# A graph network on one core: one scatter of edge counts under way at a time, in place of up to eight

## The chip, the cores and the metric

The kernel runs on one core of one Trainium2 chip. The metric is the device time of one execution in microseconds. Before the change it is 4290.07 us, the median of three runs (4288.07, 4290.07 and 4296.16).

## The reference

Four graph layers run one after the other over the same graph of 3125 nodes (256 features each) and 50,000 directed edges, sorted by target node. After each one its result is added to the nodes and normalised over the features.

```
x = layernorm(x + L0(x))   # x @ w_self + segment_sum(edge_weight * x[src], dst) @ w_neigh + bias
x = layernorm(x + L1(x))   # attention, 8 heads of 32: scores of src, dst and edge features, softmax per dst
x = layernorm(x + L2(x))   # GCN (degree-normalised sum), then two attention layers of 4 heads of 64
x = layernorm(x + L3(x))   # three GIN layers: (h + segment_sum(h[src], dst)) through two 256x256 products
```

What matters here: the GCN and the three GIN layers need, for every node, the plain sum of its neighbours' rows. With a matrix A that holds the number of edges from each source to each target, that sum is one dense product, A times the node rows. A is the same in all four.

## The kernel before, in words

The nodes lie in 25 tiles of 128 rows, the edges in 391 tiles of 128, which together with the target tiles make 416 steps.

**Layer 0** (to about 905 us in the profile). A loop over the steps multiplies, sums runs of equal targets on TensorE and adds the sums into four tables in HBM, `t_neigh`, by indirect DMAs that GpSimd issues (`l0_scatter`, L606). During that loop ScalarE also issues DMAs that clear the matrix A in HBM (`t_adj`, L1208, semaphore `adj_zero`), and VectorE and ScalarE count the equal edges and work out each one's cell.

**The counts.** `adjacency` (L621 to L629) writes A: 391 indirect DMAs on GpSimd, one for an edge tile, each of 128 fp16 counts (one a partition) to 128 cells of `t_adj` in HBM. Its loop is the only code that the diff touches. DMA j tells of its landing on semaphore j mod 8 of the list `(moved + gath)`, 16 steps a DMA, and `written(j)` (L347) is the pair of semaphore and value that says that DMA j has landed. L696 then waits until the last of all eight have landed, and L697 is a memset of one column in `early_sb`, which tells VectorE (`early_one`, waited for at L2158) and also ends the use of `early_sb`, where the scatters' indices lay.

**Behind it on GpSimd**, in the order of its instruction stream: `gathers(0, ...)` (L651), 416 indirect DMAs that fetch the source rows of attention layer 1, 1 KB a partition; `carry_ends("gcn")`; `gathers_x`, 416 for the next attention layer (L691); `gathers(2, ...)`, 416 more (L651). The buffers hold 96 tiles. The first gathers wait for `table0`, the node rows in HBM. In layer 1 only the first 64 tiles may be fetched early: before the ninth group of eight, `looked_up` (L661 to L665) waits until all edge scores of layer 1 are done (`sc_dv`), because the buffers hold their operands till then.

**Beside it**, on the other engines, after layer 0: `first_layer_nodes` (L802 and L811 on TensorE, L2119 on VectorE, L1390 on ScalarE) loads the four tables, does the node products of layer 0, the norm and the products of layer 1, and writes `table0`. Then `look_up(0, 8)` scores all steps in 104 quarters of four steps (L873, L881, L891 and L902 on TensorE, L1886 to L1913 on VectorE), a short softmax part follows, and `add_up(0, ...)` multiplies the gathered rows, step by step, by one-hot matrices (L981), with the sum into `accum` on VectorE (L2053). `add_up` is paced by the slower of the gathers and its own engines. The two later attention layers repeat the pattern with 192 and 96 tiles fetched early.

**Who reads `t_adj`.** SyncE waits at L540 and L544 for all the semaphores above; its reads of A begin with the GCN layer, behind `add_up(0)`.

Of the kernel before, what the change touches and what calls it, by code (L numbers as in the profile page):

```python
# [49 lines left out]
NACC = 4  # L50
# [18 lines left out]
def build(nc, a):  # L69

    with ExitStack() as ctx:
# [264 lines left out]
        def count(name, n):  # L336

            return done(name), stage[name][1] + n
# [8 lines left out]
        def written(j):  # L347

            u = j % (2 * NACC)
            return (moved + gath)[u], 16 * (L0K if u < NACC else 0) + 16 * (j // (2 * NACC) + 1)  # L350
# [233 lines left out]
        def _(pool):  # L584
# [36 lines left out]
            def adjacency():  # L621

                pool.wait_ge(*count("adj_zero", 16 * CLEAR * NG))
                pool.wait_ge(*count("counts", 1))
                for j in range(EDGES_T):
                    if j >= 2 * NACC:
                        pool.wait_ge(*written(j - 2 * NACC))
                    pool.indirect_dma_start(t_adj, bass.IndirectOffsetOnAxis(ap=adj_x[:, j:j + 1], axis=0), counts[:, j:j + 1],  # L628
                                            None).then_inc((moved + gath)[j % (2 * NACC)], 16)  # L629

# [48 lines left out]
            def gathers_x():  # L679
# [3 lines left out]
                for n in range(S // HU):  # L683
                    if n >= RG[1] // HU:
                        pool.wait_ge(msg_ready, S + HU * n - RG[1] + HU)
                    for c in (2 * n, 2 * n + 1):
# [3 lines left out]
                        for u in range(c % 2 * GU, c % 2 * GU + GU):  # L690
                            pool.indirect_dma_start(x_rows[n % (RG[1] // HU)][:, u, :], None, table[1],  # L691
                                                    bass.IndirectOffsetOnAxis(ap=src_x[:, n * HU + u:n * HU + u + 1], axis=0)).then_inc(gath[c % NACC], 16)

            adjacency()
            for u in range(2 * NACC):
                pool.wait_ge((moved + gath)[u], counts_at[u])  # L696
# [1658 lines left out]
```

## Time and profile before

| what | us |
|---|---|
| median of three runs | 4290.07 |
| span of the one profiled execution | 5597.1 |
| layer 0's scatters, first to last start | 63.5 to 905.3 |
| the scatters of counts, first to last start | 909.9 to 1437.7 |
| first gather of layer 1, first gather after `looked_up` | 1532.69, 2019.38 |
| GpSimd busy, over the span | 2329.1 (42%) |
| TensorE matmuls busy, over the span | 3296.1 (59%) |

The page gives the span of the profiled execution and no other time for it, so the span stands for its own time. It is 1307.0 us above the median of the runs; the page of the profile doesn't say why. Times in the profile are from the span's start. Busy time of GpSimd (POOL) in an indirect DMA is its own work on it; the landing of the data is told by a semaphore and has no row.

### The profile page before, as it was taken

The page shows a single profiled execution, that of the slowest core. Times are in us where ns is not written, and L with a number is a line of the kernel's source. Part 1 is how long each engine was busy: PE and PEld are TensorE (multiplying, and loading weights), DVE is VectorE, ACT ScalarE, POOL GpSimd, SP SyncE. Part 2 cuts the span into 40 slices and gives each one's busy share as a digit, 9 for nine tenths or more (in the row PEclk, how much of TensorE's full clock was granted, in tenths as well). Part 3 has the DMA queues.
Part 4 walks back from the last instruction along what each step waited for, and adds up shares of the span by engine and source line. Part 5 has one row for each costly group of instructions (what it writes and reads, how often), then busy time and mean ns, then how long its engine had stood idle before and what let it go on. Part 6 is the DMA issues. An engine that isn't in the chain of part 4 may idle for free. (4 is left out here: it accounts for less than half of the span.)

```text
span 5597.1 us, 67496 instructions
## 1 busy us (share of the span) xinstructions
PE 3296.1 (59%) x16088; PEld 2121.1 (38%) x16089; DVE 2608.5 (47%) x6268; ACT 1784.1 (32%) x3811; POOL 2329.1 (42%) x2110
## 2 busy tenths in 40 slices
PE   5566663111459965446702655671745565999998
PEld 4444442100337742223701522340623333444454
DVE  7666772010249884447201744680654458021213
ACT  3444441000349953334200133460033346020212
POOL 5777887777230046662174065306046640000000
PEclk7887886555679977667755866895866676999999
DMA  8988885100245532232512500004622231313131
GB/s 223 182 181 177 151 138 127 51 22 0 78 121 149 148 97 86 84 88 91 184 33 63 145 22 21 12 14 131 189 61 86 86 112 60 104 61 104 60 106 40
DMA packets 413937, 543.83 MB, mean 97 GB/s; under 512 B 139432, under 2 KB 303361, under 8 KB 413363
## 3 DMA queue, kind: packets, MB, share of 16 engines
q1 hardware_dynamic: 250806, 305.92, 19.5%
q0 software_dynamic: 126368, 178.93, 15.5%
q10 hardware_dynamic: 36573, 56.91, 2.9%
q8 instruction: 62, 1.02, 0.1%
q14 instruction: 128, 1.05, 0.1%
HBM read 404.03 MB, written 141.04 MB: 97 GB/s over the span
## 5 line engine op out<-in xcount | busy, mean ns | idle before, releaser
L981 PE MATMUL ps<-shared_sb,onehot 128*128 128x264 f32 (+1 forms) x1600 | 597.6, 491 | 381.2 <-issue 238.1
L2053 DVE TENSOR_TENSOR accum<-accum,ps 128x264 f32 (+1 forms) x1248 | 530.8, 425 | 528.1 <-issue 341.8
L606 POOL DMA_INDIRECT t_neigh<-resid_sb,idx_b x416 | 655.9, 1577 | 217.8 <-issue 99.5
L1289 ACT ACTIVATE onehot<-iota,drel 128x128 f32<-128x128 f32 x1248 | 381.7, 388 | 1057.2 <-PE ps L904 697.3
L1040 PE MATMUL ps<-score_sb,shared_sb 128*128 128x512 f16 (+1 forms) x3150 | 641.7, 364 | 17.8 <-DVE shared_sb L2082 17.7
L651 POOL DMA_INDIRECT score_sb<-table,idx_a x192 | 200.1, 1042 | 920.4 <-issue 459.6
L981 PEld LDWEIGHTS ps<-shared_sb,onehot 128*128 128x128 f32 x1600 | 315.2, 229 | 664.5 <-issue 596.7
L771 PE MATMUL ps<-score_sb,onehot 128*128 x832 | 299.8, 523 | 330.7 <-DVE onehot L1737 323.0
L651 POOL DMA_INDIRECT shared_sb<-table,idx_a x384 | 363.0, 945 | 240.1 <-ACT idx_a L1272 129.5
L628 POOL DMA_INDIRECT t_adj<-counts,early_sb x391 | 410.0, 1049 | 122.0 <-issue 122.0
L638 POOL TENSOR_SCALAR onehot<-iota,carry_d 98x512 bf16<-98x512 f32 x28 | 43.6, 1562 | 976.8 <-PE ps L1057 814.0
L1040 PEld LDWEIGHTS ps<-score_sb,shared_sb 128*128 128x128 bf16 x3150 | 309.1, 99 | 339.1 <-issue 11.4
L691 POOL DMA_INDIRECT resid_sb<-table,src_x x224 | 212.3, 948 | 360.2 <-DVE shared_sb L2039 243.0
L771 PEld LDWEIGHTS ps<-score_sb,onehot 128*128 128x128 f32 x832 | 205.2, 258 | 408.3 <-issue 371.5
L881 PE MATMUL ps<-not_lo,lo_hot 128*128 128x400 bf16 x416 | 135.9, 367 | 306.1 <-DVE score_sb L1886 151.5
L1886 DVE TENSOR_REDUCE score_sb<-ps 128x400 f32 x208 | 119.6, 575 | 337.2 <-remote 263.1
L651 POOL DMA_INDIRECT resid_sb<-table,idx_a x192 | 181.5, 945 | 191.9 <-DMA t_resid<-resid_sb 92.4
L2119 DVE TENSOR_TENSOR resid_sb<-resid_sb,ps 128x256 f32<-128x256 f32 x50 | 20.7, 421 | 504.9 <-remote 397.7
L2039 DVE TENSOR_TENSOR shared_sb<-shared_sb,ps 128x256 f32<-128x256 f32 x512 | 212.8, 416 | 84.2 <-issue 60.0
L902 PE MATMUL ps<-score_sb,onehot 128*128 x832 | 226.1, 416 | 39.8 <-DVE score_sb L1908 23.9
L2291 DVE TENSOR_TENSOR accum<-accum,ps 128x1024 f32<-128x1024 f32 (+1 forms) x21 | 23.2, 1107 | 484.2 <-PE ps L1057 483.9
L1187 ACT ACTIVATE resid_sb<-ps 128x1024 f32<-128x1024 f32 x104 | 106.4, 1023 | 436.1 <-PE ps L780 243.1
(390 smaller groups left out, 6578.7 us busy)
## 6 DMA issues: line engine op xcount, KB each, us to landing
score_sb<-t_adj SPq DMA_DIRECT2D x105, 640.0 KB, 3.9
accum<-t_hot SPq DMA_DIRECT2D x208, 256.0 KB
accum<-t_drel SPq DMA_DIRECT2D x208, 128.0 KB
shared_sb<-t_key SPq DMA_DIRECT2D x104, 256.0 KB
t_hot<-shared_sb SPq DMA_DIRECT2D x104, 256.0 KB
t_adj<-accum ACTq DMA_DIRECT2D x70, 320.0 KB
shared_sb<-t_adj SPq DMA_DIRECT2D x35, 640.0 KB, 9.3
t_neigh<-accum ACTq DMA_DIRECT2D x4, 3328.0 KB
```

The lines of the kernel that those rows point to most:

```text
L606: pool.indirect_dma_start(t_neigh[u], bass.IndirectOffsetOnAxis(ap=idx_b[:, q * L0H + u:q * L0H + u + 1], axis=0), msg[:, q * L0H + u, :], ...
L628: pool.indirect_dma_start(t_adj, bass.IndirectOffsetOnAxis(ap=adj_x[:, j:j + 1], axis=0), counts[:, j:j + 1], None).then_inc((moved + gath ...
L651: pool.indirect_dma_start(around[g][at][:, u, 0:w], None, tab, bass.IndirectOffsetOnAxis(ap=idx_a[:, at * HU + u:at * HU + u + 1], axis=0) ...
L691: pool.indirect_dma_start(x_rows[n % (RG[1] // HU)][:, u, :], None, table[1], bass.IndirectOffsetOnAxis(ap=src_x[:, n * HU + u:n * HU + u ...
L771: mm = pe.matmul(ps[:, 2 * h + u // 2, (u % 2) * D:(u % 2) * D + D], hot_t0[:, h, u * P:(u + 1) * P], hrows[:, bass.ds(at[u], 1), 0:D], st ...
L881: pe.matmul(ps[:, b if k == 0 else q % 2, 0:n_to * NT * H], lo_hot[:, q, :], not_lo[:, to, :].unsqueeze(2).to_broadcast([P, n_to, H, NT]), ...
L902: mm = pe.matmul(ps[:, 4 + j, 0:GW], hot, hrows[:, bass.ds(at[q * QU + j], 1), :], start=True, stop=True)
L981: pe.matmul(ps[:, RING[(HU * h + u) % len(RING)], 0:w], onehot[:, h % 2 * HU + u, :], around[g][place(g, i, h)][:, u, 0:w], start=True, st ...
L1040: mm = pe.matmul(ps[:, 2 * (i % 3) + f, 0:w], h_gin[:, t, m, f * P:(f + 1) * P], ring["gin"][:, at % HOLD, c, 0:w], start=(t == 0 and m == ...
L1289: last = act.activation(onehot[:, h % 2 * HU + u, :], iota[:, 0:P], ACT.Abs, bias=drel[:, bass.ds(step + u, 1)], scale=-1.0)
L2039: dve.tensor_tensor(v, of_src, now_w[:, u, 0:H].unsqueeze(2).to_broadcast([P, H, D // H]), ALU.mult).then_inc(msg_ready, 1)
L2053: dve.tensor_tensor(to, to, bank.unsqueeze(1), ALU.add).then_inc(step_acc, 1)
```

## The change

In `adjacency`, the wait before scatter j is for scatter j - 1 (from the second scatter on), where it was for scatter j - 8 (from the ninth on). The number of scatters, their data, their semaphores and the final waits stay as they are.

```diff
                 for j in range(EDGES_T):
-                    if j >= 2 * NACC:
-                        pool.wait_ge(*written(j - 2 * NACC))
+                    if j >= 1:
+                        pool.wait_ge(*written(j - 1))
                     pool.indirect_dma_start(t_adj, bass.IndirectOffsetOnAxis(ap=adj_x[:, j:j + 1], axis=0), counts[:, j:j + 1],
                                             None).then_inc((moved + gath)[j % (2 * NACC)], 16)
```

## Rows read from the trace of the kernel before

**Rows 1.** The page, busy tenths in 40 slices of 140 us each.
```profile
PE   5566663111459965446702655671745565999998
POOL 5777887777230046662174065306046640000000
```
**Rows 2.** Line 628 alone: duration min/median/max in ns, first and last start.
```profile
L628 POOL DMA_INDIRECT t_adj<-counts,early_sb x391: 954/959/7867, 909.9 to 1437.7; - x196
```
**Rows 3.** GpSimd's groups: busy and mean ns, idle before them and its releasers.
```profile
L606 POOL DMA_INDIRECT t_neigh<-resid_sb,idx_b x416 | 655.9, 1577 | 217.8 <-issue 99.5 <-DMA t_neigh<-resid_sb,idx_b 80.7 <-DMA t_neigh<-accum 30.3
L628 POOL DMA_INDIRECT t_adj<-counts,early_sb x391 | 410.0, 1049 | 122.0 <-issue 122.0
L651 POOL DMA_INDIRECT shared_sb<-table,idx_a x384 | 363.0, 945 | 240.1 <-ACT idx_a L1272 129.5 <-issue 110.6
```
**Rows 4.** Timeline of GpSimd: start, duration, instruction [idle before <-releaser].
```profile
1431.53 0.96 POOL L628 DMA_INDIRECT t_adj<-counts,early_sb  x1 [0.30 <-issue]
1432.80 1.07 POOL L628 DMA_INDIRECT t_adj<-counts,early_sb  x1 [0.30 <-issue]
...
1437.68 1.10 POOL L628 DMA_INDIRECT t_adj<-counts,early_sb  x1 [0.30 <-issue]
1440.17 0.11 POOL L697 MEMSET early_sb<- 128x8 f32 x1 [1.39 <-DMA t_adj<-counts,early_sb]
1532.69 1.01 POOL L651 DMA_INDIRECT resid_sb<-table,idx_a  x1 [92.41 <-DMA t_resid<-resid_sb]
```
**Rows 5.** GpSimd later: the 64th gather, and the first after `looked_up`.
```profile
1612.74 0.95 POOL L651 DMA_INDIRECT early_sb<-table,idx_a  x1 [0.30 <-issue]
2019.38 3.62 POOL L651 DMA_INDIRECT score_sb<-table,idx_a  x1 [405.69 <-issue]
```
**Rows 6.** The whole core by windows: length, then each engine's busy time, clock, DMA.
```profile
core 0: us, PE busy (x) PEld busy (x) DVE busy (x) ACT busy (x) POOL busy (x), PEclk, DMA share, GB/s
1514.00:2015.00 501.00, 414.00 (x2694) 321.99 (x2691) 372.02 (x464) 384.96 (x413) 60.55 (x64) 0.91 0.56 145
2019.00:2640.00 621.00, 329.69 (x912) 181.85 (x912) 346.84 (x937) 213.45 (x613) 354.47 (x354) 0.71 0.29 85
2777.00:3187.00 410.00, 127.19 (x1755) 101.59 (x1755) 110.92 (x362) 0.68 (x3) 183.45 (x192) 0.64 0.32 86
2790.00:3013.00 223.00, 13.09 (x85) 7.88 (x85) 5.29 (x17) 0.00 (x0) 168.99 (x178) 0.50 0.14 33
3217.00:3709.00 492.00, 304.94 (x832) 153.92 (x832) 295.68 (x840) 196.11 (x552) 212.18 (x224) 0.76 0.07 15
3600.00:3700.00 100.00, 92.69 (x277) 41.05 (x276) 94.59 (x278) 65.79 (x185) 0.00 (x0) 1.00 0.00 1
3780.00:4063.00 283.00, 124.61 (x1768) 101.19 (x1768) 110.58 (x364) 1.21 (x5) 90.78 (x96) 0.71 0.54 155
4093.00:4655.00 562.00, 312.76 (x832) 173.57 (x832) 294.05 (x836) 201.39 (x591) 305.54 (x322) 0.71 0.29 87
```
**Rows 7.** Node products on VectorE and TensorE, during the scatters of counts and after.
```profile
917.46 11.62 PE L802 MATMUL ps<-weights,shared_sb 128*128 128x256 f32 x40 [30.45 <-DVE resid_sb L2119]
1130.09 0.42 DVE L2119 TENSOR_TENSOR resid_sb<-resid_sb,ps 128x256 f32<-128x256 f32 x1 [10.78 <-remote]
1479.01 4.75 PE L802 MATMUL ps<-weights,shared_sb 128*128 128x272 f32 x20
1488.98 5.06 PE L802 MATMUL ps<-weights,shared_sb 128*128 128x272 f32 x20
```
**Rows 8.** Windows of one line: L902 (eight matmuls a quarter), L2053 (one a step).
```profile
1800.00:1900.00 100.00, 52.38 (x200) 35.94 (x200) 1.00 0.57 148
3600.00:3700.00 100.00, 58.62 (x139) 1.00 0.00 1
```
**Rows 9.** Timelines of VectorE and GpSimd: an indirect DMA that waits for VectorE.
```profile
11.52 0.16 DVE L1628 CAST te_i<-ps 104x4 int32<-104x4 f32 x1 [3.38 <-PE ps L737]
12.01 1.18 POOL L595 DMA_INDIRECT shared_sb<-in_dst,te_i  x1 [9.21 <-DVE te_i L1628]
```
**Rows 10.** GpSimd in layer 0: one of the long waits for a landing.
```profile
859.23 1.54 POOL L606 DMA_INDIRECT t_neigh<-resid_sb,idx_b  x1 [6.98 <-DMA t_neigh<-resid_sb,idx_b]
```

## The prediction

> **What bounds the kernel now.** I read the busy tenths first. GpSimd is at 7 tenths or more through slices 7 to 9 while TensorE falls to 1: the scatters of counts run there, and little else does [rows 1]. Line 628 starts at 909.9 us and ends its starts at 1437.7; its group has 410.0 us busy and 122.0 idle for 391, so 1.36 us a scatter on average, 1.26 at the usual pace (0.96 of work and 0.30 between) [rows 2, 3]. With up to eight under way none of them waited for a landing: all 122.0 us of idle time are "issue" [rows 3].
>
> The timeline of GpSimd then gives the slack as the profile has it. After the last scatter the engine idles 92.41 us for `table0`, fetches 64 tiles till 1612.74, and idles 405.69 us until the scores of layer 1 are done, at 2019.38 [rows 4, 5]. By these rows the scatters could end some 498 us later for nothing.
>
> That reading must be held against the runs. The span is 5597.1 us, the median 4290.07: the profiled execution is 1307 us longer. The windows show where time of that size lies. While GpSimd issues indirect DMAs without a pause, the other engines crawl: in 2790 to 3013 TensorE did 85 matmuls, and in the rest of 2777 to 3187 it did 1670 in 187 us [rows 6]. A node product was followed 10.78 us later by its sum on VectorE while the scatters ran, and afterwards a group of five tiles took 10 us (1479.01 to 1488.98) [rows 7]. I put the 1307 us down to these stretches, stage by stage, each repriced at its own undisturbed pace:
>
> - Gathers take 1.25 us each (0.945 and 0.30) [rows 3]. The window 2019 to 2640 holds the last 352 of layer 1: 621 us against 440 and about 20 of end, 161 less. The last one holds 320: 562 against 420, 142 less [rows 6].
> - The lookups of the later layers need 1768 matmuls at 8.9 a us (1670 in 187), 198 us: 410 and 283 become 198 each, 212 and 85 less [rows 6].
> - The middle `add_up` has nearly half of its tiles early and goes at 139 steps in 100 us [rows 8]: 299 for 492, 193 less [rows 6].
> - From the end of layer 0 (905.3) to the release at 2019.38, 1114 us. GpSimd's own work is 391 x 1.26 = 493, 12 for the start (the gap of 4.6 and 7 more in the first scatter, of 7867 ns), 64 x 1.25 = 80: 585 [rows 2, 3]. The others need about 150 for the node products (the first ten tiles took 11.62 us, 29 for 25; ten groups of 10; some loading) [rows 7], 416 for 104 quarters at 25 in 100 us [rows 8], 566. The later is 585: 529 less.
>
> The sum is 1322 us, against 1307. So in a timed execution, as I read it, GpSimd's scatters and gathers themselves bound this stretch, and the 498 us of slack is of the profiled execution alone.
>
> In a sentence apart: the Trainium skill (NOTIFIC — the notification-queue block, "Overflow: three behaviours, one of which stalls the engine") says that a full record queue may be set to stall the engine that writes to it. By that rule the crawl could belong to the profiling and the change would cost the timed runs its full price; if instead the crawl is the kernel's own, the rows above leave the change nearly free. No run shown here tells which; only the difference of 1307 us speaks for the first.
>
> **The change part by part.**
>
> The issue work stays: 391 indirect DMAs of the same size, no instruction added but the form of 390 waits. What is removed is the overlap of a scatter's landing with the next one's issue.
>
> The period of a lone scatter has one row: the last starts at 1437.68, and the memset that waits for its landing starts at 1440.17, 2.49 us on, of which the scatter's work is 1.10 [rows 4]. With the usual 0.96 that is 2.35. The waiter is now an indirect DMA and not a memset; one that waited for VectorE started 0.33 us after the end of its releaser (11.68 to 12.01) [rows 9], and part of that is in the memset's 1.39 already. I take 2.40. The change adds 2.40 - 1.26 = 1.14 us, 390 times: 445 us.
>
> The bounds of that period: from below 1.26, if a landing were over within the 0.30 between two; from above 7.4 under heavy traffic, since in layer 0 four scatters 1.84 us apart were under way and the wait was mostly over in that time (80.7 us of waits in all, a long one of 6.98) [rows 3, 10]. Those carry 1 KB a partition and add in HBM; ours carry 2 bytes. The last scatter, alone, is the nearest row. About 20 scatters run beside the loads of the four tables and some 160 beside the lookups, at a DMA share of 0.56 [rows 6]; I add 40 us for these, between nothing and 360 (2 us each).
>
> In sentences apart: the Trainium skill (DMA: Bandwidth & Descriptors, "Anatomy of one DMA — SWDGE (gpsimd) path") gives such a DMA a fixed cost of about 2.0 us, mostly the receipt from HBM. As an estimate by that page, 0.96 + 2.0 + 0.3 = 3.3 us a scatter would add 790 us; the row's 1.39 us after the scatter's work is against it.
>
> What is queued behind: GpSimd runs in order, so L697 and all 416 gathers of layer 1 move by the same amount, and VectorE's `early_one` with them; `add_up(0)` eats at 0.72 us a step (139 in 100) [rows 8] what comes at 1.25, so it hides nothing. SyncE's wait for the eight semaphores comes later anyway. Slack in the timed runs is 0 by the ledger (585 against 566); if the node products or lookups run slower than I priced, up to 100 us.
>
> Sum: 445 + 40 - 0 = 485 us on the 4290 of the runs: **4775 us**. Against the profile's own span the same change gives another figure: 910 + 391 x (1.36 + 1.14) + 40 puts the last scatter at about 1928, 64 gathers end at 2008, the release stood at 2019. So I expect the profiled span within 70 us of 5597.
>
> **The rivals.**
>
> *The cover holds (4300 us).* The timed runs have the profile's slack. For it: the rows of the slack are plain [rows 4, 5]. Against it: 1307 us would have no place. The time would be 4290 and about 0 to 25.
>
> *Faster (4210 us).* The crawl is the kernel's own and is lifted where GpSimd now pauses 1.4 us a scatter: the node products and `look_up(0)` finish earlier, and the gate is GpSimd itself. The release was at 2019; at 2.35 us and no traffic GpSimd has its 64 tiles at 918 + 390 x 2.35 + 80 = 1915, 104 us sooner, of which I take 80. It decides below (2019 - 80 - 918) / 390 = 2.62 us a scatter. For it: the crawl goes with GpSimd's issue in three places [rows 6, 7]. Against it: the same 1307 us.
>
> *Landings are slow (5080 us).* A lone landing costs 2 us more than the issue hides, or traffic of the lookups costs 2 us a scatter: 3.3 us, + 790. For it: the loaded rows of layer 0 [rows 10]. Against it: 1.39 us in the only lone row.
>
> *The wait is idle.* If a landing were over before the next scatter could start, nothing would change. The memset's 1.39 us excludes it [rows 4].
>
> **How the numbers follow.** Forecast 74%, cover holds 9%, faster 5%, slow landings 9%, something else 3%. The forecast's own range is from 4290 + 390 x 0.95 - 100 = 4560 (2.2 us a scatter, 100 us of slack) to 4290 + 445 + 200 = 4935; stretched towards the slow landings I give 4545 to 4970, which leaves out the two cases at 4300 and below and the slowest. A change under 0.2% (about 9 us) can't be told from none here. Faster by more: 5%. Within: 5%, a part of the case in which the cover holds. Slower: 90%.
>
> **What would show it.** In the new profile line 628 should start 2.4 to 2.6 us apart, with its idle time put down to its own DMA (about 1.4 us each, 550 in all), its last start at 1880 to 1980, and the idle 405.69 us before the gather behind `looked_up` nearly gone. TensorE in slices 7 to 12 should be busier, since GpSimd pauses. The span should hardly move though the time rises by over 10%. The prediction is wrong if the scatters are under 1.8 us apart, or if the time stays within 100 us of 4290 with the scatters at 2.4: then the ledger of the 1307 us is wrong and the slack was real.

## The result, and the profile after

The changed kernel takes 4964.36 us (median of four runs, 4954.72 to 4968.28), the kernel before 4290.94 (four runs, 4288.07 to 4296.16): 1.1562 times as long, 95% interval 1.1546 to 1.1579, or 673 us more. The forecast was 4775 in a range of 4545 to 4970, so the median lies 6 us inside its upper end.

The page of the changed kernel: span, then busy tenths, clock and DMA in 40 slices, here of 124 us.

```profile
span 4958.7 us, 67496 instructions
PE   5666665589980000056667869866687649999998
POOL 5777787522224343477772377753367720000000
DMA  9899888756650000033344661116633523223230
```

In the stretch where [rows 1] had TensorE at 1 (slices 7 to 9 there, some 980 to 1400 us), it is now at 8 and 9 (slices 8 to 11 here), and then at 0 for five slices: everything waits for GpSimd. The line's own rows, against [rows 2, 3]:

```profile
L628 POOL DMA_INDIRECT t_adj<-counts,early_sb x391: 957/957/7868, 915.0 to 2113.8; - x196
  DMA t_adj<-counts,early_sb: 795.5, 390
  issue: 3.2, 1
DMA to landing us min/median/max: 2.1/2.1/10.9
```

Each of 390 scatters now waits for a landing, 795.5 us in all, and first to last start is 1198.8 us instead of the 527.8 of [rows 2]. The last line counts a landing from the scatter's start: 2.1 us for at least half of them. The timeline of GpSimd shows two paces (start, duration, idle before it): beside the lookups, and alone, with the end of the row of scatters.

```profile
1120.84 0.96 POOL L628 DMA_INDIRECT t_adj<-counts,early_sb  x1 [3.66 <-DMA t_adj<-counts,early_sb]
1125.09 0.96 POOL L628 DMA_INDIRECT t_adj<-counts,early_sb  x1 [3.29 <-DMA t_adj<-counts,early_sb]
1129.30 0.96 POOL L628 DMA_INDIRECT t_adj<-counts,early_sb  x1 [3.26 <-DMA t_adj<-counts,early_sb]
...
1699.91 0.96 POOL L628 DMA_INDIRECT t_adj<-counts,early_sb  x1 [1.42 <-DMA t_adj<-counts,early_sb]
1702.31 0.96 POOL L628 DMA_INDIRECT t_adj<-counts,early_sb  x1 [1.44 <-DMA t_adj<-counts,early_sb]
...
2113.80 0.96 POOL L628 DMA_INDIRECT t_adj<-counts,early_sb  x1 [1.44 <-DMA t_adj<-counts,early_sb]
2116.14 0.11 POOL L697 MEMSET early_sb<- 128x8 f32 x1 [1.38 <-DMA t_adj<-counts,early_sb]
2117.10 1.00 POOL L651 DMA_INDIRECT resid_sb<-table,idx_a  x1 [0.85 <-issue]
```

Alone a scatter takes 2.40 us; beside the lookups 4.2. Behind the last one the 416 gathers follow without the stop of 405.69 us of [rows 5]. One engine that waited for all this is VectorE, before its memset behind `early_one`:

```profile
DVE score_sb L2159 <- POOL early_sb L697: 590.7, 1, 590.7
```

**The profile of before did not stand for the timed runs.** This profiled execution took as long as the timed ones (span 4958.7, its own time 4960.56), while that of before was 1307 us longer. I had the kernel before profiled once more, unchanged. Its expectation:

> The kernel before, unchanged, profiled once more. If its scatters make the profiled execution crawl, the span is again about 5600 us beside a time of 4290; if that was a matter of one execution, the span is some 15 us or less below its time of 4290, and the slack before the gather behind the release is then read from a profile that stands for the timed runs: theory A says 0 to 30 us.

Measured: 4300.45 us with a span of 4298.6. The crawl of [rows 6, 7] is gone. The second profile of the kernel before, its page:

```profile
span 4298.6 us, 67496 instructions
PE   5565666647888858666877985777866399899998
POOL 5777778777777687773177775254777100000000
```

Its line 628 alone:

```profile
L628 POOL DMA_INDIRECT t_adj<-counts,early_sb x391: 954/959/7871, 919.1 to 1427.1; - x196
```

And its timeline of GpSimd at the end of the scatters, at the place where the 405.69 us had stood, and at the last gather of layer 1:

```profile
1427.13 0.95 POOL L628 DMA_INDIRECT t_adj<-counts,early_sb  x1 [0.30 <-issue]
1433.18 0.11 POOL L697 MEMSET early_sb<- 128x8 f32 x1 [5.09 <-DMA t_adj<-counts,early_sb]
1434.14 1.00 POOL L651 DMA_INDIRECT resid_sb<-table,idx_a  x1 [0.85 <-issue]
...
1520.32 0.94 POOL L651 DMA_INDIRECT early_sb<-table,idx_a  x1 [0.30 <-issue]
1521.57 0.95 POOL L651 DMA_INDIRECT score_sb<-table,idx_a  x1 [0.31 <-issue]
...
1978.38 0.95 POOL L651 DMA_INDIRECT shared_sb<-table,idx_a  x1 [0.30 <-issue]
```

Between the 64th gather and the first behind `looked_up` there are only the usual 0.31 us: GpSimd bounds the stretch. By how much, VectorE's last instruction of the lookups tells, here and then in e3 (below), where GpSimd did wait for it and its gather started at 1489.98, 0.96 us after that instruction's end:

```profile
1512.90 1.29 DVE L1913 TENSOR_REDUCE score_sb<-score_sb 128x1088 f32 x1 [0.36 <-DVE score_sb L1908]
```

```profile
1487.73 1.29 DVE L1913 TENSOR_REDUCE score_sb<-score_sb 128x1088 f32 x1 [0.36 <-DVE score_sb L1908]
```

With the same 0.96 us the lookups would have let the gather start at about 1515 in the kernel before; it started at 1521.57, some 6 us later. From the first scatter to the last gather of layer 1 (2636.52 in the changed kernel, 1978.38 here) it is 1721.5 us after and 1059.3 before, 662 more; the two spans differ by 660. The row of scatters alone is 691 us longer (1198.8 against 508.0). Of that 29 come back by the last gather: 4 in the wait for the last landing and 25 in the gathers, which keep to their usual 1.25 us in the changed kernel. So the whole loss arises in GpSimd's scatters, and none of it is won back behind layer 1's gathers. The last gather of layer 1 in the changed kernel:

```profile
2636.52 0.95 POOL L651 DMA_INDIRECT shared_sb<-table,idx_a  x1 [0.30 <-issue]
```

### The profile page after: what moved, and what is told of

Its sections match the earlier page's. It is cut to its first block and busy times, and to the rows that moved or that the text cites. A ratio compares the mean times of both kernels' runs of the same rounds, so it can differ in the third digit from the quotient of the medians.

```text
span 4958.7 us, 67496 instructions
## 1 busy us (share of the span) xinstructions
PE 3243.0 (65%) x16088; PEld 2087.0 (42%) x16089; DVE 2591.4 (52%) x6268; ACT 1790.6 (36%) x3811; POOL 2315.3 (47%) x2110
## 5 line engine op out<-in xcount | busy, mean ns | idle before, releaser
L628 POOL DMA_INDIRECT t_adj<-counts,early_sb x391 | 404.2, 1034 | 798.6 <-DMA t_adj<-counts,early_sb 795.5
L981 PE MATMUL ps<-resid_sb,onehot 128*128 128x265 f32 (+1 forms) x384 | 150.5, 514 | 671.8 <-DVE resid_sb L2039 603.6
L2053 DVE TENSOR_TENSOR accum<-accum,ps 128x264 f32 (+1 forms) x1248 | 528.0, 423 | 11.2 <-PE ps L981 4.0
L771 PE MATMUL ps<-score_sb,onehot 128*128 x832 | 307.0, 533 | 326.6 <-DVE onehot L1737 326.4
L981 PEld LDWEIGHTS ps<-shared_sb,onehot 128*128 128x128 f32 x1600 | 300.6, 221 | 493.0 <-DVE shared_sb L2039 245.3
L981 PEld LDWEIGHTS ps<-resid_sb,onehot 128*128 128x128 f32 x384 | 78.6, 236 | 742.5 <-DVE resid_sb L2039 674.8
L1298 ACT ACTIVATE ps<-score_sb 128x64 f32<-128x64 f32 (+1 forms) x156 | 34.0, 218 | 702.6 <-DVE resid_sb L2039 618.6
L651 POOL DMA_INDIRECT score_sb<-table,idx_a x192 | 181.4, 945 | 223.8 <-DMA table<-score_sb 92.1
L780 PE MATMUL ps<-shared_sb,resid_sb 128*128 128x256 f32 x832 | 232.9, 430 | 2.2 <-issue 2.2
```

Of the source, the lines that this page charges most:

```text
L651: pool.indirect_dma_start(around[g][at][:, u, 0:w], None, tab, bass.IndirectOffsetOnAxis(ap=idx_a[:, at * HU + u:at * HU + u + 1], axis=0) ...
L771: mm = pe.matmul(ps[:, 2 * h + u // 2, (u % 2) * D:(u % 2) * D + D], hot_t0[:, h, u * P:(u + 1) * P], hrows[:, bass.ds(at[u], 1), 0:D], st ...
L780: mm = pe.matmul(ps[:, 4 + 2 * h + u // 2, (u % 2) * D:(u % 2) * D + D], eq[:, h * L0H + u, :], slots[:, h * L0H + u, 0:D], start=True, st ...
L981: pe.matmul(ps[:, RING[(HU * h + u) % len(RING)], 0:w], onehot[:, h % 2 * HU + u, :], around[g][place(g, i, h)][:, u, 0:w], start=True, st ...
L2053: dve.tensor_tensor(to, to, bank.unsqueeze(1), ALU.add).then_inc(step_acc, 1)
```

## The experiments

The times of e1 to e4 are medians of four or five executions, beside a kernel before at 4305.37 us (median of eight, 4296.12 to 4318.20); e5 to e8 have one timed execution each, beside one of before at 4298.57. Theory A: a landing costs 1.4 us beyond the scatter's work when alone and some 3.2 beside the lookups' traffic, and with k under way it is shared by k.

**e1, two under way.**

```diff
-                    if j >= 1:
-                        pool.wait_ge(*written(j - 1))
+                    if j >= 2:
+                        pool.wait_ge(*written(j - 2))
```

> Scatter j waits for scatter j - 2: two under way. Theory A (the price is the landing, 2.4 us a scatter alone and about 4.2 beside the lookups' DMA traffic, and it is shared by all that are under way): 2.1 us a scatter to about 1475 us, 1.26 after, last start at about 1630, so 1711 with the 64 gathers against 1495 to 1520 before; 4480 to 4510 us. Rival B (beside the lookups GpSimd itself is held up, on its way to SBUF, and only 1.4 us of each 4.2 is landing): 2.8 us a scatter beside the lookups, 4560 to 4620 us.

4542.59 us, ratio 1.0547 (1.0518 to 1.0577), 237 us over before. **e8, three under way** (`j >= 3`, `j - 3`):

> Scatter j waits for scatter j - 3. Theory A: 4.2 / 3 = 1.4 us beside the lookups, 0.14 over the issue pace on some 300 scatters, 40 us later on GpSimd, of which some cover takes a part: 4290 to 4335 us. Rival B: over 4450 us.

4445.20 us, 147 over. **e2, four under way** (`j >= 4`, `j - 4`):

> Scatter j waits for scatter j - 4. Theory A: 4.2 / 4 is under the issue pace of 1.26, so the scatters end as before: 4280 to 4310 us. Rival B: 2.8 us a scatter beside the lookups as with any number under way, over 4500 us. It also shows whether the profiled execution is as far above the timed ones as that of the kernel before (1307 us) or not at all, as with one under way.

4364.54 us, ratio 1.0133 (1.0105 to 1.0162), 59 over. Theory A was too cheap in all three: its ranges were 4480 to 4510, 4290 to 4335 and 4280 to 4310. The first two times lie nearer to rival B's (4560 to 4620, over 4450); only the third is far from it (over 4500). What rules B out are the periods: it had 2.8 us a scatter beside the lookups with any number under way, and each one more under way brings the period down. Line 628 alone, window 1100 to 1200 of each, beside the lookups (scatters in 100 us; clock; DMA share; GB/s), in the changed kernel, with two, three, four under way, and before:

```profile
1100.00:1200.00 100.00, 22.19 (x24) 1.00 0.63 145
```

```profile
1100.00:1200.00 100.00, 39.09 (x41) 1.00 0.67 142
```

```profile
1100.00:1200.00 100.00, 53.63 (x56) 1.00 0.68 140
```

```profile
1100.00:1200.00 100.00, 66.21 (x70) 1.00 0.69 135
```

```profile
1100.00:1200.00 100.00, 75.92 (x80) 1.00 0.70 137
```

With two under way and the DMA queues quiet, e1 is down at the issue pace (the whole core; GpSimd's 79 scatters in 100 us are 1.27 each):

```profile
1600.00:1700.00 100.00, 0.00 (x0) 0.00 (x0) 0.00 (x0) 0.00 (x0) 75.67 (x79) 0.50 0.02 0
```

Beside the lookups the periods are 4.2, 2.44, 1.79, 1.43 and 1.25 us. Times the number under way (one to four) that is 4.2, 4.9, 5.4 and 5.7: beside traffic a landing takes longer the more are under way, or varies so that the wait for the slowest counts. Why was not taken apart. None of the three reaches the kernel before, and even four lose 1.3%.

**e3, 196 scatters in place of 391, up to eight under way.** The other half of the adjacency stays empty.

```diff
-EDGES_T = (E + P - 1) // P
+EDGES_T = 196
```

> The kernel before with 196 scatters of counts in place of 391 (half the adjacency stays empty, so the later sums lack those edges), up to eight under way. Theory A (in timed runs the scatters have next to no slack, but the lookups end within 30 us of them): GpSimd is ready 246 us sooner, the release then waits for the lookups: 4260 to 4290 us. Rival C (the lookups are done long before, GpSimd alone bounds): about 4045 us. Rival D (the profile's 498 us of slack was real): 4290 us exactly as before, and a longer row of scatters would be free, which one scatter at a time already speaks against.

4277.94 us, ratio 0.994 (0.9919 to 0.9961): 27 us less. The slack has changed sides. In the profile of e3 GpSimd now idles before the gather behind `looked_up`, for the lookups:

```profile
1489.98 3.62 POOL L651 DMA_INDIRECT score_sb<-table,idx_a  x1 [223.90 <-issue]
```

The gather comes at 1489.98 against 1521.57, 32 us sooner. Only some 6 of them are GpSimd's lead over the lookups in the kernel before; the other 25 are lookups that end sooner (VectorE's last at 1487.73 against 1512.90) now that no scatters run beside their second half. Rivals C and D are out.

**e4, the same 196, one under way.**

> 196 scatters (the other half of the adjacency stays empty), one under way at a time. Theory A: by the profile of the changed kernel scatter 196 starts at 1642.5, 150 of them before the lookups are over, so GpSimd has its 64 tiles at about 1725 against 1495 to 1520: 4490 to 4515 us, about a third of the full price of 673 us, since most of it would be hidden by the lookups. Rival E (every scatter costs the same 1.72 us of the total, wherever it runs): half the price, about 4627 us.

4494.17 us, ratio 1.044 (1.0412 to 1.0469), 189 over before. Theory A's range (4490 to 4515) holds. Half of the scatters cost 28% of the loss: most of it is hidden by the lookups, and only what passes their end counts. Rival E, an even price, would have given some 340. Against e3, which has the same 196 scatters with up to eight under way, the wait costs 216 us, which is also far from 340.

**e5, no traffic beside most scatters.** SyncE starts the lookups' DMAs after the last landing.

```diff
+            for u in range(2 * NACC):
+                sp.wait_ge((moved + gath)[u], counts_at[u])
             score_rows(0)
```

> The changed kernel, and SyncE starts the lookups' DMAs only after the last scatter has landed, so most scatters run with no traffic beside them. Theory A: 2.40 us a scatter from about 1010 us on (4 to 5 us beside the loads of the tables before), last start at about 1895; the time itself is not the question, some 5100 us, since the lookups then come behind. If the long periods were due to the cells written or to how far the row of scatters has come, they would stay at 4.2 in their first third.

One execution: 5151.48 us. The last scatter starts at 1918.6, where 1895 was expected; the first starts at 927.8, 13 us later than in the changed kernel. The line alone in e5 (L630 there), where the changed kernel had 24 in 100 us and TensorE, VectorE and ScalarE at over 85%:

```profile
1100.00:1200.00 100.00, 39.98 (x42) 0.50 0.01 0
1200.00:1300.00 100.00, 39.62 (x43) 0.50 0.01 0
1300.00:1400.00 100.00, 40.10 (x42) 0.50 0.01 0
```

42 in 100 us is 2.4 us each, from the first hundred on: neither the cells nor the place in the row matter. But both the traffic and the engines' work were gone here. A short stretch of the same profile, before the lookups, has the one without the other. The whole core (TensorE, its weight loads, VectorE, ScalarE, GpSimd; clock; DMA share), and GpSimd in it:

```profile
998.00:1020.00 22.00, 22.00 (x120) 18.92 (x119) 11.09 (x38) 14.41 (x42) 9.09 (x10) 1.00 0.02 2
```

```profile
1012.41 0.96 POOL L630 DMA_INDIRECT t_adj<-counts,early_sb  x1 [1.44 <-DMA t_adj<-counts,early_sb]
1014.79 0.96 POOL L630 DMA_INDIRECT t_adj<-counts,early_sb  x1 [1.42 <-DMA t_adj<-counts,early_sb]
```

With TensorE busy all the time, VectorE half and ScalarE two thirds of it, but a DMA share of 0.02, the period is still 2.4 us. **e6** turns the other of the two up: one more DMA a quarter.

```diff
+                    sp.dma_start(t_more[bass.ds(4 * i + q, 1), :, :].rearrange("a p e -> p (a e)"), iota[:, :]).then_inc(done("more"), 16)
```

> The changed kernel with one more DMA in each of the 104 quarters of the lookups of layer 1: 256 KB from SBUF to an unused place in HBM. Theory A: the traffic beside the scatters sets their landing, so beside the lookups the period goes from 4.2 to 5 us or more, fewer are done by the time that the lookups end, and the time is 30 to 100 us above 4964. Rival B (GpSimd is held up by the other engines' work in SBUF): 4.2 us as before, the time within 20 us of 4964.

One execution: 5025.80 us, 61 over the changed kernel (the kernel before took 8 us more beside it than beside the changed kernel, so it may be 8 less). The line alone in e6 (L632 there), with the DMA share up from 0.63 to 0.76:

```profile
1100.00:1200.00 100.00, 18.93 (x20) 1.00 0.77 190
1200.00:1300.00 100.00, 18.41 (x20) 1.00 0.76 196
1300.00:1400.00 100.00, 19.15 (x20) 1.00 0.74 191
```

20 in 100 us is 5.0 each, with the lookups' compute no busier (1768 matmuls in 1100 to 1400 against 1898 in the changed kernel). So it is the traffic that makes a landing long, and the engines' compute alone does not. Which part of the traffic does it (the DMA engines, their queues, or HBM itself) no run tells apart.

## Why the prediction was right, point by point

**The period of a lone scatter.** Forecast 2.40 us from one row [rows 4]; measured 2.40 where the DMA queues are quiet. The 0.33 us of [rows 9] did not come on top: the idle time before the next scatter is 1.42 to 1.44 against the memset's 1.38 in the same profile.

**The ledger of the 1307 us and the slack.** Forecast: no slack in a timed execution, GpSimd ready at 585 us after the end of layer 0 and the lookups at 566. In the second profile of before layer 0 ends at 914.3 and the gather behind `looked_up` starts at 1521.57, 607 us later, with GpSimd idle for nothing but the 5.09 us of the last landing; the lookups would have let it start at about 1515, after 601. The distance was forecast at 19 us and is 6, and the step held: the change found no slack. The profile's own 498 us of slack [rows 4, 5] belonged to one execution. Had they been real, the change would have cost an estimated 164 us (662 less 498) and not 673.

The agreement of the whole ledger, 1322 us against 1307, is in part luck. Against the second profile its stages are off by more than their sum: from the end of layer 0 to the gather behind `looked_up` it takes 507 us less than the first (forecast 529), the middle `add_up` takes 349 us and not 299 (137 less in place of 193), while the stretches between the `add_up`s lose 257 and 119 us and not 212 and 85.

**What made the crawl.** Here the prediction was wrong in a side step. It tied the crawl to GpSimd's issuing without a pause, and so forecast a profiled span within 70 us of 5597. But in the second profile of before GpSimd issues at the same pace (75.92 us busy in 100) and TensorE is 89% busy beside it. None of the nine other profiles has it: each span is within 2 us of that execution's own time (e2, which issues nearly as densely, 4367.0 and 4368.80). The cause stays open. The ledger could do without the cause, since it priced each stage at the pace of an undisturbed stretch of the same trace. The sign that TensorE would be busier in slices 7 to 12 came true, but not since GpSimd pauses: the second profile of before has TensorE at 7 and 8 in that stretch as well.

By the Trainium skill (NOTIFIC — the notification-queue block, "Overflow: three behaviours, one of which stalls the engine") a full record queue can be set to stall the engine that writes to it. That such a crawl would belong to a profiled execution and not to the timed ones agrees with 4290 beside 5597; that records were the cause no run here shows.

**The term that was mis-sized: landings beside traffic.** Forecast 40 us, between 0 and 360. Measured: 1198.8 us from first to last start, less 390 x 2.40 = 936, is 263 (7 of it the long first scatter, which both kernels have). Of this 242 arise before 1475 us, when the lookups are over: 133 scatters ran there, 4.2 us apart at a DMA share of 0.62, so each cost 1.8 us more than alone. The prediction had some 180 of them and gave each 0.22 us. It weighed them by the nearest row in kind, the last scatter [rows 4], and that row was quiet only because of the crawl: the lookups, which normally run beside it, had not begun. In the second profile of before the same last landing is waited for 5.09 us, not 1.39. The only rows of landings under traffic were those of layer 0 [rows 3, 10].

Three signs of the prediction fail by this term: the scatters were to start 2.4 to 2.6 us apart throughout, with 550 us of waits (795.5 measured) and the last start at 1880 to 1980 (2113.8). The rival of slow landings had named the condition, 2 us a scatter by the traffic of the lookups, and held in part: 1.8 us, but on a third of the scatters. That the total still fell within the range, by 6 us, is luck as much as reasoning: the range as it was added up ended at 4935, and the stretch towards that rival took it to 4970.

With 263 for 40 the sum would have been 4998. The second profile of before accounts for 46 us less, since its GpSimd was a little slower than the pace that the sum used: 508.0 us of scatters where 390 x 1.26 is 491, 3.7 us more until the memset, 87 us for the 64 early gathers where the changed kernel needs 80, and 457 for the other 352 where it needs 439. That makes 4952. The timed difference (673) is 13 us above that of the two profiles (660), which brings it to about 4964.

In a sentence apart: the Trainium skill (DMA: Bandwidth & Descriptors, "Latency and other measured facts") says that HBM's access time is 0.2 us on average and up to 2 at high load, and that it makes up most of a DMA's fixed cost. The trace agrees in kind: 1.4 us after the scatter's work alone, 3.3 beside a share of 0.63. The same page's fixed cost of about 2.0 us agrees with the quiet landing if it is counted from the scatter's start, 2.1 us; the prediction's estimate of 790 us added it to the 0.96 us of work, and came near the measured 691 only since the landings beside traffic were longer.

**What hides it.** Forecast: nothing after the scatters. From the first scatter on, the last gather of layer 1 comes 662 us later, and the span is 660 longer: nothing after layer 1's gathers hides it, as forecast.

## What to carry to other kernels

A wait for the preceding DMA turns its landing, which many under way had hidden, into time on the issuing engine: 1.14 us a scatter here over the issue pace when the core's DMA queues are idle, 3 us when they are two thirds busy, so price the landing by a row of the same traffic. Keep more under way than the quiet latency asks for: two would do alone, but beside the lookups four still lost 1.3%. Ask of a quiet row whether it is quiet in a timed execution too: the one lone landing of the first profile was 1.39 us, and 5.09 in the second. And hold the profile's span against the timed runs first: a slack of 498 us was read from an execution that ran 1307 us longer than the ones that count.

## What the runs showed of the hardware

- A 128-element scatter of 2 bytes each to HBM: 0.96 us of GpSimd's work, and the next one, which waits for its landing, starts 1.4 us after that work with the DMA share at 0.01 (also with TensorE 100% busy), some 3.3 at 0.63, about 4.0 at 0.76.
- The slowing goes both ways. In 1100 to 1400 us TensorE did 1898 matmuls in the changed kernel (71 scatters, one under way) and 1765 in the second profile of before (238 scatters, up to eight). Between them lie 1865 with two under way (123 scatters) and 1828 with three (168); four gave 1745 (204). These kernels differ in nothing but that wait. The whole core in those windows:

```profile
1100.00:1400.00 300.00, 281.52 (x1898) 219.99 (x1897) 262.92 (x328) 270.93 (x292) 67.43 (x71) 1.00 0.63 144
```

```profile
1100.00:1400.00 300.00, 266.45 (x1765) 204.02 (x1764) 243.96 (x306) 252.69 (x272) 227.73 (x238) 0.99 0.69 135
```

- One profiled execution of a kernel can be 30% longer than all its timed ones (5597.1 against 4290), with the same 67496 instructions and the second profile of the same kernel within 2 us of its time.
